# Column sums moved from GpSimd to VectorE, two thirds of each row piece to ScalarE, normalising and scaling of x to GpSimd

### What does this kernel compute?

```python
def _layernorm(x, axis=-1, eps=1e-05):
    m = jnp.mean(x, axis=axis, keepdims=True)
    v = jnp.var(x, axis=axis, keepdims=True)
    return (x - m) / jnp.sqrt(v + eps)

# x (8192, 256), adj (8192, 8192), W (256, 256), b (256,), all float32
def _L0_gnn_ref(x, adj, W, b):
    deg = adj.sum(axis=1)
    dis = (deg + 1e-8) ** (-0.5)
    a_norm = dis[:, None] * adj * dis[None, :]
    h = a_norm @ x
    return h @ W.T + b

h = jnp.maximum(_layernorm(x), 0.0)
out = x + _L0_gnn_ref(h, adj, W, b)
```

### What does the change do?

VectorE takes the adds of the chunks into `at_sum`, each at the step at which its chunk lands. Each row load is divided 1776 to 960 columns (ScalarE to VectorE) in place of 1368 to 1368. GpSimd takes the normalising and the scaling of x, of other and of own tiles (relu and scaling in one tensor_scalar), beside the powers that it had; the statistics of x stay on VectorE. The lags by which turning, powers, scaling and own products follow in the static order change too. The ring has three slots as before.

```diff
-PIECE = THIRDS[0] // 2
-ROW_SLOTS = 6
+ACT_SHARE = (1776, 1776, 1760)
+ROW_SLOTS = 3
...
-    _widths = [_w // 2 for _w in THIRDS for _ in range(2)]
+    _widths = [_part for _w, _act in zip(THIRDS, ACT_SHARE) for _part in (_act, _w - _act)]
...
-TURN_LAG = (1.1, 0.3, 0.3, 0.2, 0.2, 0.8)
-POWER_LAG, SCALE_LAG, PRODUCT_LAG = 0.1, 0.2, 0.3
-TURN_STEP = [step + lag for step, lag in zip(PART_STEP, TURN_LAG)]
+TURN_LAG = 0.01
+POWER_LAG, SCALE_LAG, PRODUCT_LAG = 0.01, 0.02, 0.5
+TURN_STEP = [step + TURN_LAG for step in PART_STEP]
...
-FIRST_NORMS = (-0.9, 0.68, 1.02, 1.4)
...
-NORM_STEP = [FIRST_NORMS[i] + 0.01 * j if i < GROUP_SLOTS else X_TILES[i][0] - X_AHEAD + 1.7 + 0.2 * j
+NORM_STEP = [STATS_STEP[i] + 0.01 + 0.01 * j
              for n in range(OTHERS) for i in range(GROUPS) for j in range(GROUP) if X_TILES[i][j] == n]
...
-OWN_NORM_STEP = [OWN_X_STEP[m // QUARTER_TILES] + 1.5 + 0.1 * (m % QUARTER_TILES) for m in range(OWN_TILES)]
+OWN_NORM_STEP = [OWN_STATS_STEP[m // QUARTER_TILES] + 0.01 + 0.01 * (m % QUARTER_TILES) for m in range(OWN_TILES)]
...
 ACT_ORDER = sorted(
     [(LOAD_STEP[q], 0, "sum", q) for q, load in enumerate(LOADS) if load[3] == "act"]
-    + [(n + 1.13 if n < OTHERS - 1 else n + 1, 1, "scale", n) for n in range(OTHERS)]
     + [(X_STEP[i], 3, "x", i) for i in range(GROUP_SLOTS, GROUPS)]
     + [(0.6, 5, "late_hT", i) for i in range(LATE)] + [(0.9, 5, "late_hW", i) for i in range(LATE)]
-    + [(TURN_STEP[e] + SCALE_LAG, 2, "scale_own", e) for e in range(len(PARTS))]
     + [(EVICT_STEP[i], 4, "evict", a) for i, a in enumerate(FINAL_QUARTERS)])
 DVE_ORDER = sorted(
     [(LOAD_STEP[q], 0, "sum", q) for q, load in enumerate(LOADS) if load[3] == "dve"]
     + [(n + 1, 1, "degree", n) for n in range(OTHERS)]
     + [(STATS_STEP[i], 2, "stats", i) for i in range(GROUPS)]
-    + [(NORM_STEP[n], 3, "norm", n) for n in range(OTHERS)]
+    + [(CHUNKS[c][0], 3, "add", c) for c in range(len(CHUNKS))]
     + [(OWN_STATS_STEP[b], 4, "own_stats", b) for b in range(QUARTERS)]
-    + [(OWN_NORM_STEP[m], 5, "own_norm", m) for m in range(OWN_TILES)]
     + [(TURN_STEP[e], 6, "own_degrees", e) for e in range(len(PARTS))]
     + [(EVICT_STEP[i], 7, "evict", a) for i, a in enumerate(FINAL_QUARTERS)])
 POOL_ORDER = sorted(
-    [(CHUNKS[c][0], 0, "add", c) for c in range(len(CHUNKS))]
-    + [(n + 1, 1, "power", n) for n in range(OTHERS)]
+    [(n + 1, 0, "power", n) for n in range(OTHERS)]
+    + [(n + 1, 1, "scale", n) for n in range(OTHERS)]
     + [(STATS_STEP[i], 2, "power_var", i) for i in range(1, GROUPS)]
-    + [(OWN_STATS_STEP[b], 3, "power_own_var", b) for b in range(QUARTERS)]
-    + [(TURN_STEP[e] + POWER_LAG, 4, "power_own", e) for e in range(len(PARTS))]
-    + [(ADD_STEP[i], 5, "bias", a) for i, a in enumerate(FINAL_QUARTERS)])
+    + [(NORM_STEP[n], 3, "norm", n) for n in range(OTHERS)]
+    + [(OWN_STATS_STEP[b], 4, "power_own_var", b) for b in range(QUARTERS)]
+    + [(OWN_NORM_STEP[m], 5, "own_norm", m) for m in range(OWN_TILES)]
+    + [(TURN_STEP[e] + POWER_LAG, 6, "power_own", e) for e in range(len(PARTS))]
+    + [(TURN_STEP[e] + SCALE_LAG, 7, "scale_own", e) for e in range(len(PARTS))]
+    + [(ADD_STEP[i], 8, "bias", a) for i, a in enumerate(FINAL_QUARTERS)])
...
         def row_piece(q):
-            half, width = q % 2, LOADS[q][2]
+            at_column = LOADS[q - 1][2] if q % 2 else 0
             if q >= END_FROM:
-                return slot(END_SLOT[(q - END_FROM) // 2])[:, half * width:(half + 1) * width]
-            return row_slot(q)[:, half * width:(half + 1) * width]
+                return slot(END_SLOT[(q - END_FROM) // 2])[:, at_column:at_column + LOADS[q][2]]
+            return row_slot(q)[:, at_column:at_column + LOADS[q][2]]
 
...
-            def scale(n):
-                act.wait_ge(dis_ready, n + 1)
-                if n < LATE_FROM:
-                    act.wait_ge(x_normed, LATE + n + 1)
-                    nc.scalar.activation(hd(n), hd(n), ACT.Relu, scale=dis[:, n:n + 1]).then_inc(hd_ready, 1)
-                else:
-                    i = n - LATE_FROM
-                    act.wait_ge(hW_ready, LATE)
-                    nc.scalar.activation(hW[:, i, :], hW[:, i, :], ACT.Copy, scale=dis[:, n:n + 1]).then_inc(hW_scaled, 1)
...
-            def scale_own(e):
-                first, count = PARTS[e]
-                act.wait_ge(own_normed, first + count)
-                act.wait_ge(dis_own_ready, e + 1)
-                for m in range(first, first + count):
-                    nc.scalar.activation(own_hd(m), own_hd(m), ACT.Relu, scale=dis_own[:, m:m + 1]
-                                         ).then_inc(hd_own_ready, 1)
-
...
+                if g >= 2:
+                    dve.wait_ge(x_normed, (g - 1) * GROUP)
...
-            def norm(n):
-                i, j = x_place(n)
-                dve.wait_ge(rstd_ready, i + 1)
-                nc.vector.tensor_scalar(hd(n), hd(n), mv[:, i % 2, j, 0:1], rstd[:, i % 2, j:j + 1],
-                                        ALU.subtract, ALU.mult).then_inc(x_normed, 1)
...
-            def own_norm(m):
-                dve.wait_ge(own_rstd_ready, m // QUARTER_TILES + 1)
-                nc.vector.tensor_scalar(own_hd(m), own_hd(m), own_mv[:, m, 0:1], own_rstd[:, m:m + 1],
-                                        ALU.subtract, ALU.mult).then_inc(own_normed, 1)
...
+            def add_chunk(c):
+                _, _, _, tiles, first, count = CHUNKS[c]
+                columns = at_sum[:, T * first:T * (first + count)]
+                wait_for_chunk(dve, c)
+                if c == 0:
+                    dve.wait_ge(at_sum_filled, 1)
+                for j in range(tiles):
+                    dve.wait_ge(chunk_added, ADDED[c] + j)
+                    nc.vector.tensor_tensor(columns, columns, chunk_tile(c, j), ALU.add).then_inc(chunk_added, 1)
...
-            def add_chunk(c):
-                _, _, _, tiles, first, count = CHUNKS[c]
-                columns = at_sum[:, T * first:T * (first + count)]
-                wait_for_chunk(pool, c)
-                for j in range(tiles):
-                    pool.wait_ge(chunk_added, ADDED[c] + j)
-                    nc.gpsimd.tensor_tensor(columns, columns, chunk_tile(c, j), ALU.add).then_inc(chunk_added, 1)
...
+            def norm(n):
+                i, j = x_place(n)
+                pool.wait_ge(rstd_ready, i + 1)
+                nc.gpsimd.tensor_scalar(hd(n), hd(n), mv[:, i % 2, j, 0:1], rstd[:, i % 2, j:j + 1],
+                                        ALU.subtract, ALU.mult).then_inc(x_normed, 1)
+
+            def scale(n):
+                pool.wait_ge(dis_ready, n + 1)
+                if n < LATE_FROM:
+                    pool.wait_ge(x_normed, LATE + n + 1)
+                    nc.gpsimd.tensor_scalar(hd(n), hd(n), 0.0, dis[:, n:n + 1], ALU.max, ALU.mult).then_inc(hd_ready, 1)
+                else:
+                    i = n - LATE_FROM
+                    pool.wait_ge(hW_ready, LATE)
+                    nc.gpsimd.tensor_scalar(hW[:, i, :], hW[:, i, :], dis[:, n:n + 1], None, ALU.mult).then_inc(hW_scaled, 1)
+
+            def own_norm(m):
+                pool.wait_ge(own_rstd_ready, m // QUARTER_TILES + 1)
+                nc.gpsimd.tensor_scalar(own_hd(m), own_hd(m), own_mv[:, m, 0:1], own_rstd[:, m:m + 1],
+                                        ALU.subtract, ALU.mult).then_inc(own_normed, 1)
+
+            def scale_own(e):
+                first, count = PARTS[e]
+                pool.wait_ge(own_normed, first + count)
+                pool.wait_ge(dis_own_ready, e + 1)
+                for m in range(first, first + count):
+                    nc.gpsimd.tensor_scalar(own_hd(m), own_hd(m), 0.0, dis_own[:, m:m + 1], ALU.max, ALU.mult
+                                            ).then_inc(hd_own_ready, 1)
...
+            nc.gpsimd.memset(at_sum[:, :], 0.0).then_inc(at_sum_filled, 1)
             power_var(0)
-            nc.gpsimd.memset(at_sum[:, :], 0.0).then_inc(at_sum_filled, 1)
-            pool.wait_ge(at_sum_filled, 1)
```

More of the change, by code:

```diff
@@ L63 @@
     _k = _p - WIDE_FROM
-    _ring = ROW_SLOTS // 2
     if _k < 0:
-        ROW_SLOT.append((_p % _ring, _p - _ring if _p >= _ring else None, _p // _ring + 1))
+        ROW_SLOT.append((_p % ROW_SLOTS, _p - ROW_SLOTS if _p >= ROW_SLOTS else None, _p // ROW_SLOTS + 1))
     elif _k < WIDE_SLOTS:
-        ROW_SLOT.append((_ring + _k, None, 1))
+        ROW_SLOT.append((ROW_SLOTS + _k, None, 1))
     else:
-        _before = _p - WIDE_SLOTS - _ring
+        _before = _p - WIDE_SLOTS - ROW_SLOTS
         ROW_SLOT.append((ROW_SLOT[_before][0], _before, ROW_SLOT[_before][2] + 1))
@@ L296, in build_program @@
     nc = bass.Bass("TRN2", target_bir_lowering=False)
-    rows = nc.dram_tensor("rows", [OTHERS, len(THIRDS), T, 2 * PIECE], F32, kind="ExternalInput").ap()
+    rows = nc.dram_tensor("rows", [OTHERS, len(THIRDS), T, THIRDS[0]], F32, kind="ExternalInput").ap()
```

(57 more changed lines are left out.)

### What did one profiled run look like?

One profiled execution on the slowest core, in us unless ns is written; L12 is line 12 of the kernel. 1 busy time (PEld: TensorE's weight loads), 2 busy tenths in 40 slices (PEclk: granted clock), 3 DMA queues, 4 the chain that ended last, 5 costly groups with the idle time before them and its releaser, 6 DMA issues.

```text
span 695.0 us, 6454 instructions; the slowest of 8 cores (666.4 to 695.0 us)
## 1 busy us (share of the span) xinstructions
PE 524.4 (75%) x1280; PEld 259.6 (37%) x1280; DVE 359.1 (52%) x548; ACT 241.5 (35%) x370; POOL 392.3 (56%) x386
## 2 busy tenths in 40 slices
PE   0758549555535587975787765999699999999997
PEld 0423223222212233322333222344235546566786
DVE  4745554433543274543533753755377555554643
ACT  2434343222223253333332333332233334444540
POOL 2633633779998944456667686539877663100014
PEclk9978888886767898999868897899989999999999
DMA  7999999999999999999999999999999999999993
GB/s 298 427 421 427 422 426 422 423 419 423 419 421 418 422 372 410 425 422 419 425 422 425 421 414 415 366 405 420 422 405 406 419 418 405 379 429 420 424 413 147
DMA packets 41223, 282.10 MB, mean 406 GB/s; under 512 B 4576, under 2 KB 4704, under 8 KB 18912
## 3 DMA queue, kind: packets, MB, share of 16 engines
q1 hardware_dynamic: 38304, 276.45, 96.1%
q10 hardware_dynamic: 2880, 5.24, 2.0%
HBM read 279.58 MB, written 2.10 MB: 405 GB/s over the span
## 4 chain that ended last, share of the span: by engine, by line
DMA 57%; PE 17%; DVE 12%; POOL 8%; issue 4%; ACT 1%; SPq 1%; DVEq 0%; POOLq 0%; ACTq 0%
DMA row_sb<-rows 49%; PE acc L548 11%; DMA at<-turned 7%; POOL at_sum L807 7%; DVE sums L686 7%; PE acc L590 3%; DVE parts L753 3%; PE acc L578 2%; ACT row_sb L622 1%; DVE at L796 1%; ACT hd_own L652 0%; POOL dis_own L834 0%; DVE blocks L743 0%; DVE folded L747 0%; PE acc L572 0%
## 5 line engine op out<-in xcount | busy, mean ns | idle before, releaser
L548 PE MATMUL acc<-at,xs 128*128 128x512 f32 (+1 forms) x752 | 362.4, 642 | 147.8 <-ACT xs L628 147.8
L807 POOL TENSOR_TENSOR at_sum<-at_sum,at 128x512 f32<-128x512 f32 (+1 forms) x282 | 324.6, 1151 | 135.0 <-DMA at<-turned 103.4
L686 DVE TENSOR_REDUCE sums<-row_sb 128x1 f32<-128x1368 f32 (+1 forms) x135 | 212.4, 1574 | 273.0 <-DMA row_sb<-rows 272.9
L548 PEld LDWEIGHTS acc<-at,xs 128*128 128x128 f32 x752 | 159.6, 216 | 346.1 <-issue 343.4
L622 ACT ACTIVATE row_sb<-row_sb 128x1368 f32<-128x1368 f32 (+1 forms) x135 | 180.7, 1338 | 281.6 <-DMA row_sb<-rows 281.2
L548 PE MATMUL acc<-at,hd_own 128*128 128x512 f32 (+1 forms) x280 | 106.4, 532 | 1.8 <-ACT hd_own L652 1.8
L817 POOL TENSOR_TENSOR dis<-dis,mhalf 128x1 f32<-128x1 f32 x48 | 26.5, 551 | 104.7 <-DVE dis L691 104.7
L548 PEld LDWEIGHTS acc<-at,hd_own 128*128 128x128 f32 x280 | 53.0, 190 | 54.3 <-issue 52.4
L628 ACT ACTIVATE xs<-xs,dis 128x256 f32<-128x256 f32 x44 | 22.4, 508 | 109.8 <-POOL dis L817 109.8
L711 DVE TENSOR_SCALAR xs<-xs,mv,rstd 128x256 f32<-128x256 f32 x48 | 33.4, 702 | 1.0 <-POOL rstd L823 1.0
L823 POOL TENSOR_TENSOR rstd<-vare,mhalf 128x2 f32<-128x2 f32 x24 | 17.0, 709 | 22.8 <-DVE vare L706 21.8
(11 more groups left out here) (45 smaller groups left out, 144.7 us busy)
## 6 DMA issues: line engine op xcount, KB each, us to landing
row_sb<-rows SPq DMA_DIRECT2D x90, 1368.0 KB, 11.8
row_sb<-rows SPq DMA_DIRECT2D x45, 1360.0 KB, 12.3
at<-turned SPq DMA_DIRECT2D x64, 512.0 KB, 14.0
at<-turned SPq DMA_DIRECT2D x31, 1024.0 KB, 12.8
at<-rows SPq DMA_DIRECT2D x6, 1368.0 KB, 14.8
xs<-x_others ACTq DMA_DIRECT2D x20, 256.0 KB, 8.0
at<-rows SPq DMA_DIRECT2D x2, 1360.0 KB, 14.7
hd_own<-x_own SPq DMA_DIRECT2D x4, 512.0 KB, 12.7
```

What stands on the lines that cost most here:

```text
L548: last = pe.matmul(acc[h][a][:, at_column:at_column + T * CHUNKS[c][5]], scaled[:, h * T:(h + 1) * T], chunk_tile(c, j), start=(k == FIRST ...
L686: nc.vector.tensor_reduce(row_sum(q), row_piece(q), AX_X, ALU.add).then_inc(dve_summed, 1)
L807: nc.gpsimd.tensor_tensor(columns, columns, chunk_tile(c, j), ALU.add).then_inc(chunk_added, 1)
```

### How fast was the old version?

| what | value |
|---|---|
| time, median of 3 runs | 696.38 us (695.66 to 696.53) |
| span of the profiled execution, slowest core (3) | 695.0 us |
| TensorE busy, of 695.0 | 524.4 us; granted clock 0.71 in 140 to 235 us, 0.93 in 460 to 510, 1.00 from 510 on |
| VectorE busy | 359.1 us |
| ScalarE busy | 241.5 us |
| GpSimd busy | 392.3 us; 84.4 of the 95 us from 140 to 235, 39.9 of the 50 from 460 to 510 |
| moved by DMA | 282.10 MB, mean 406 GB/s; 420 in 460 to 510 us, 386 in 425 to 460, 407 in 570 to 640 |
| products of the last four tiles (L590) | 128 of 27.8 us in all, the last ending at 691.3 us |
| TensorE waiting for a scaled x (L548 for L628) | 147.8 us in 29 waits |
| a 128x512 copy on VectorE (L768) | 0.69 us |
| the longest waits of the load queue | row slots held by ScalarE's sums 433.5 us, by VectorE's 31.9; chunk slots held by products 37.2 |

### Faster or slower?

Run time went up by 2.6%.

The changed kernel takes 715.08 us (714.12 to 716.54, 4 runs) against 696.45 us (695.66 to 697.41): ratio 1.0264, 95% interval 1.0242 to 1.0286, so 18.6 us slower. The profiled execution spans 715.1 us against 695.0.

A forecast was written before the change was run, and what follows sets the result against it. The prediction took transfers and TensorE to share the bound: 8 us off TensorE (some 5 idle, about 2 clock, 1 turning), cut to about 7 by the loads, gave 689.0 us, range 682.5 to 696.5.

The forecast's parts named there:

- A late gap of TensorE reaches the end almost whole: TensorE, full from slice 25 of 40 except slice 28, idles 6.36 us before row tile 32's products; nearly all lengthens the kernel.
- the 8 us of the forecast: Sum taken off TensorE: some 5 us of idle, about 2 of clock, 1 at a later turning; loads cut it to about 7.
- 2 for the clock: The late tile's 16 products take 9.7 us against 7.0 elsewhere as the granted clock sank; about 2 us would come back.
- The bound that the prediction did set: Last late tile scaled at 677.00, then 7 us of products and 4 us of output: near 688 unless loads finish sooner.
- The power and scaling right behind the degree: With the adds off GpSimd, power and scaling follow a row tile's degree within about 1.5 us, giving TensorE some 5 us.
- Row slots come free, the load rate should dip less: ScalarE no longer waits for the late power, so row slots come free without a 7 us stall and loads dip less.
- ScalarE's stall behind the power: ScalarE's scaling waits for the power delayed by GpSimd's adds, a 7 us stall holding row slots; the change removes it.
- busy sum: VectorE gains about 150 us of adds, saves about 60 on reduces, loses the norms: near 420 us of 695, so unbound.
- The costs of single instructions: Estimates: 0.6 us for a VectorE add, about 1.15 us for its reduce (from 1.57), about 1.65 for ScalarE's piece (from 1.34).
- The path to a slower end: VectorE's adds and GpSimd's passes slow each other, adds take 1.2 us, row reduces queue: about 702 us; slower had chance 0.12.

### Why was the prediction wrong?

**The main cause of the measured outcome.** The kernel went from 696.5 to 715.1 us because VectorE, which owns a share of each row piece, got the adds of the chunks into its fixed list ahead of row sums. A landed piece then waits for adds, for a chunk loaded after it, or for a turning, its slot (one of three, five near the end) isn't released, and the load queue runs dry. With the adds alone moved to VectorE the kernel took 715.9 us; with one sort key changed in that kernel, so that no row sum stands behind the add of a later chunk, it took 701.9 us. In the changed kernel the same key alone gave back less, 0.67 of 2.64% (710.6 us): there the turnings also come at once, and the row loads were reordered, which is a second cause and not VectorE's. The degree of row tile 43 came 20.1 us later than before, and from there to the end it is 58.6 us in both kernels.

The change as measured mixes three orders. Undone one after the other on the changed kernel (2.64% slower than before): VectorE's sums in load order, 1.97%; the old order of the loads too, 1.37%; the old lags of the turnings too, 0.73%. The old lags alone: 1.10%. So the shares depend on the order in which they are undone; in this one the place of the row sums on VectorE is 0.67%, the order of the loads 0.60, the lags 0.64, and 0.73 stays open.

**"A late gap of TensorE reaches the end almost whole": this step failed.** It was read from TensorE's busy tenths, which are full to the end. But TensorE can start its closing 49.3 us only after the products of row tile 43, and that tile's degree sets them: 9.3 us from the end of the degree to the close before the change and after it. Where ScalarE scaled right behind the power, with the adds alone moved, it was 8.5 us. So TensorE's lateness held some 0.8 us for the end in place of the 8 us of the forecast; all else is the arrival of rows. Nor did TensorE get the time back earlier: it waited 162.1 us for scaled x where it had waited 147.8, and the 16 products of row tile 32, at a granted clock of 0.79 in place of 0.74, took 9.06 us in place of 9.69, so 0.6 us where the forecast had 2 for the clock. The bound that the prediction did set, near 688 us from the last late tile's scaling at 677.00 us, took the wrong tile: from tile 43 the earliest end is 636.3 + 8.5 + 49.3 = 694.1 us for the loads of the kernel before.

**The power and scaling right behind the degree: half right.** The power did lose its wait: over 44 tiles it starts 0.36 us behind the degree in the mean and at most 2.84, against 1.34 and 6.61. But the power takes 0.68 us in place of 0.55, and the scaling on GpSimd 1.21 us in place of ScalarE's 0.51. From degree to scaled x it is 2.50 us in the mean against 2.55. The forecast of about 1.5 us is what the adds moved alone gave (1.43 us), with the scaling left on ScalarE. Mis-sized was GpSimd's pass, for which the forecast had no row.

**"Row slots come free, the load rate should dip less": this step failed, and it is the one that turned the sign.** ScalarE's stall behind the power did go. VectorE's replaced it: a slot is held 2.61 us in the mean against 1.95, and VectorE starts on a piece over 2 us behind ScalarE 33 times against 7. The prediction costed VectorE by its busy sum, near 420 us of 695, and not by what stands ahead of what in its list. The measured 422.7 us agree with that figure by luck: its own terms (359.1 before, 150 more for the adds, 60 less for the reduces, and the normalising, 47 us, gone) add up to 402, and the adds took 183.4 us.

**The costs of single instructions** were right for the row pieces and low for the adds: an add of 512 columns took 0.71 us (0.6 expected), VectorE's third 1.15 us (1.15), ScalarE's piece 1.68 us (1.65).

**The path to a slower end** was named in half: row reduces queueing behind adds, 702 us. It was tied to adds that take 1.2 us because both engines slow each other. They took 0.71 us, and the queueing came without that. The slowing is there but small: in the changed kernel GpSimd's scalings took 1.25 us where an add ran at the same time (27) and 1.14 where none did (17), its normalising 1.48 against 1.22 us. The Trainium skill's page "SBUF — State Buffer" (section "Who interferes with whom") says that a VectorE instruction with two inputs in SBUF contends with a GpSimd instruction that reads SBUF. These pairs of numbers agree.

**Not seen at all** was that the split of the row loads is also a sort key. ScalarE's larger share moved the step at which a load is issued, 24 row loads went behind a chunk load, and before 407 us the queue stood 12 us before a chunk load whose slot TensorE still read, with nothing in flight for part of it. With the split kept and the old load order put back the kernel went from 710.6 to 707.0 us.

**Open.** With the order of the loads, of the sums and of the turnings as before and only the work shared out as changed, the kernel took 702.7 us; with the adds alone moved and the sums in load order, 701.9 us: 0.7 and 0.8% over the kernel before. Both have the adds on VectorE in common, and the second has neither GpSimd's scalings nor the longer ScalarE pieces, so those need not be the reason. In the second the missing transfers lie in three stretches again: 382 GB/s against 396 before in 235 to 270 us, 406 against 419 in 380 to 425, 394 against 407 in 570 to 640. Pieces held 6 to 7 us by turnings and adds between 440 and 520 us don't mark it out, as the kernel before has some there too, held up to 9.4 us. What thins the transfers out is not shown. VectorE without any share of the row pieces wasn't run.

### What carries over to other kernels?

An engine whose work releases the buffers of the load queue must be costed by its order and not by its busy share: ask of each release what stands ahead of it, and whether any of that waits for something that lands later. Landing order means the order in which loads are issued; take one sort key for the load and for all who consume it, since a constant that also serves as a key (here the split of a piece) moves other things with it. Before costing a gap on a full engine, find the last input that its closing work needs: if the distance from there to the end is fixed, only that input's arrival counts.

### What did the runs show of the hardware?

A two-operation tensor_scalar over 128x256 float32 took 1.14 us for the scaling and 1.22 us for the normalising on GpSimd even where no add ran on VectorE at the same time, against 0.51 us for ScalarE's relu with scale. GpSimd isn't a cheap place for such a pass. The same normalising on VectorE took 0.70 us in the mean while GpSimd did the adds, and 0.41 us once they were gone (adds alone moved): moving work off GpSimd speeds up VectorE too, which lowers what the move of the norms could save.
